# Attention and routed experts: the experts' first 24 tiles start before the last tokens are routed

### What is the reference?

```python
x = x + tanh(g_xattn) * attention(context, layernorm(x))
h = layernorm(x) * gamma + beta
shared_out = silu(h @ sw1.T) @ sw2.T
probs = softmax(h @ router_w.T); top = argmax(probs)
routed_out = silu(h @ ew1[top].T) @ ew2[top].T * max(probs)
x = x + tanh(g_ffn) * (shared_out + routed_out)
```

### What does the change do?

- DVE makes a first table during the last attention turns (`t` = 59 to 61), from the counts after quad 11: 24 tiles that are already full. After `t` = 62 and 63 and inside the first group (`k` = 5 to 8) it makes the second table, for the other tiles.
- The weights of eight experts are transposed in the attention loop at `t` = 58 to 64: in the empty `misc` slots (`WT_EARLY`) and, at `t` = 60, 61 and 62, one more each before `shift(t-1, 0)` (`WT_LATE`). ACT copies them instead of DVE. The ninth follows the loop.
- In the last turn `shift(63, 0)` goes ahead of `weigh(62)`.
- The experts' stage begins once the stores of quads 0 to 11 are in. Quads 14 and 15 are routed inside the first group: ranks of quad 14 at `k` = 0, transposes of `h` at 1, logits at 2, best logit and exponential at 3, rows at 4. POOL's outputs of the first pairs stand behind the last stores of `rows`.
- In the first group ACT also writes the first bf16 part (L1099 of the new file), which DVE made before.
- `keep_busy` after the attention, POOL's `carry` and the hardware loops are gone; SP reads rows for six pairs at once; 71 tiles are worked, so the last pair has one; POOL is signalled per tile.

The core of the diff, in pieces by engine. The turns at which weights are transposed:

```diff
+        WT_EARLY = {B - 6: 0, B - 4: 1, B - 3: 3, B - 2: 5, B: 7}
+        WT_LATE = {B - 4: 2, B - 3: 4, B - 2: 6}
```

SP:

```diff
+            sp.wait_ge(tables_ready, 1)
+            for k in range(PAYS):
+                sp.wait_ge(sorted_out[k], 16 * EARLY_Q)
+            load_pairs(0, 6)
+            load_pairs(6, 9)
             sp.wait_ge(pads_known, 1)
...
+            load_pairs(9, SLOTS)
+            sp.wait_ge(tables_ready, 2)
             for k in range(PAYS):
...
+                sp.wait_ge(sorted_late[k], 16 * (NQ - EARLY_Q))
             sp.wait_ge(pads_out, 16 * NE)
...
+            for lo in range(SLOTS, NT // 2, 6):
+                load_pairs(lo, lo + 6)
```

DVE in the attention loop, behind it, and in a group (the second `if first` block stands behind `combine`):

```diff
+                if t == B - 5:
+                    early_tiles()
+                if t == B - 4:
+                    early_sums()
+                    experts_of(0, EARLY, full_to)
+                if t == B - 3:
+                    rows_passed(EARLY, gap)
+                    early_rows()
+                if t == B - 2:
+                    count_done()
+                if t == B - 1:
+                    rest_bases()
...
+            read_ranks(NQ - 3, 7)
+            residual(B - 2)
+            aggregate(B - 2)
+            take_place(NQ - 3)
+            finish_rows(NQ - 3)
             normalise_tile(0, 0)
+            keep_last_wT()
+            normalise(B - 1)
             normalise_tile(0, 1)
+            residual(B - 1)
+            aggregate(B - 1)
             split(0, 0)
+            dve.wait_ge(logits_done, 1)
+            best_logit(NQ - 2, 7)
+            mark_equals(NQ - 2)
+            choose(NQ - 2)
...
+                    if first and k == 0:
+                        read_ranks(NQ - 2, 7)
+                        take_place(NQ - 2)
+                        finish_rows(NQ - 2)
+                    if first and k == 3:
+                        dve.wait_ge(logits_done, 2)
+                        best_logit(NQ - 1, 7)
+                        mark_equals(NQ - 1)
+                        choose(NQ - 1)
+                    if first and k == 4:
+                        read_ranks(NQ - 1, 7)
+                        nc.vector.tensor_copy(pad_row_i[:, 0:E], free_row[:, 0]).then_inc(pads_known, 1)
+                        take_place(NQ - 1)
+                        finish_rows(NQ - 1)
...
+                    if first and k == 5:
+                        count_left()
+                    if first and k == 6:
+                        left_sums()
+                    if first and k == 7:
+                        experts_of(EARLY, REST, left_to)
+                    if first and k == 8:
+                        rows_passed(REST, gap)
+                        rest_rows()
```

The two functions that make the second table's experts and rows, of which the first serves both tables:

```diff
+            def experts_of(lo, n, to):
+                step(nc.vector.tensor_tensor(cmp_t[:, 0:n], num[:, 0:n].unsqueeze(2).broadcast_to([P, n, E]),
+                                             to[:].unsqueeze(1).broadcast_to([P, n, E]), ALU.is_ge))
+                step(nc.vector.tensor_reduce(tile_f[:, 0:n], cmp_t[:, 0:n], AX.X, ALU.add))
+                step(nc.vector.tensor_scalar(tile_e[:, lo:lo + n], tile_f[:, 0:n], float(E - 1), None, ALU.min))
...
+            def rest_rows():
+                step(nc.vector.tensor_tensor(tile_f[:, 0:REST], tile_f[:, 0:REST], rest_base[:], ALU.add))
+                nc.vector.tensor_scalar(tile_row[:, EARLY:NT], tile_f[:, 0:REST], float(E * REGION), None, ALU.min).then_inc(tables_ready, 1)
```

ACT in a group, and PE behind the attention loop:

```diff
+                    if g == 0 and k == 1:
+                        make_h(NQ - 1, 0)
+                        make_h(NQ - 1, 1)
                     silus(g, k, experts[2 * k:2 * k + 2])
...
+                    if g == 0 and k == 1:
+                        copy_h(NQ - 1, 7)
+                    if g == 0 and k == 3:
+                        exp_logits(NQ - 1)
+                    if g == 0 and 5 <= k < 5 + E - SP_PADS:
+                        write_pad(SP_PADS + k - 5)
...
-            keep_busy(36, 7)
...
-            keep_busy(20, 7)
...
+            pe.wait_ge(max_ready, 2 * B)
+            transpose_weights(E, 0)
+            project(B - 2, ranks_of=NQ - 3)
+            weigh(B - 1)
+            pe.wait_ge(wT_copied, E)
+            transpose_tile(0, 0)
+            transpose_h(NQ - 2, 1)
+            project(B - 1)
```

More of the change, by code:

```diff
@@ L487, in _ @@
                     build_lists(b - 4)
-            for b in range(B - 4 * QB + 1, B - 3 * QB + 2):
+            for b in range(B - 4 * QB + 1, B - 3 * QB + 1):
                 store_rows(b)
@@ L865, in group @@
                         combine(g - 1, SLOTS - 1)
-            group(0, first=True)
-            with dve.Fori(0, NG - 2) as gi:
-                group(gi + 1)
-            group(NG - 1, last=True)
+                    if first and k == 5:
[7 more added lines that the diff above has]
+                        rest_rows()
+            for g in range(NG):
+                group(g, first=g == 0, last=g == NG - 1)
             combine(NG - 1, SLOTS - 1)
@@ L1051, in group @@
                         copy_tileT(g + 1, 0)
+                    if g == 0 and k == 1:
+                        make_h(NQ - 1, 0)
+                        make_h(NQ - 1, 1)
                     silus(g, k, experts[2 * k:2 * k + 2])
-            group(0)
-            with act.Fori(0, NG - 2) as gi:
-                group(gi + 1)
-            group(NG - 1, last=True)
+                    if g == 0 and k == 1:
[4 more added lines that the diff above has]
+                        write_pad(SP_PADS + k - 5)
+            for g in range(NG):
+                group(g, last=g == NG - 1)
         @block.tensor
@@ L1359, in first_layer @@
                     for h in range(3):
-                        ins = nc.tensor.matmul(PS[:, s, f * 2 * P:(f + 1) * 2 * P], W1T[:, E, f, :], hpart[:, s, h],
+                        w = tiles_in(n) * P
+                        ins = nc.tensor.matmul(PS[:, s, f * 2 * P:f * 2 * P + w], W1T[:, E, f, :], hpart[:, s, h, 0:w],
                                                start=h == 0, stop=h == 2)
                 ins.then_inc(zs_psum, 1)
-                for a in range(2):
+                for a in range(tiles_in(n)):
                     e = experts[a]
@@ L1405, in group @@
                         second_layer(g - 1, SLOTS - 1, before)
+                    if first and k == 1:
+                        pe.wait_ge(ranks_read, NQ - 1)
+                        transpose_h(NQ - 1, 7)
+                    if first and k == 2:
+                        pe.wait_ge(hT_copied, NQ)
+                        last_logits(7).then_inc(logits_done, 1)
+                    if first and k == 3:
+                        rank_rows(NQ - 1, 7).then_inc(ranks_psum, 1)
                 return experts[2 * SLOTS - 2:]
-            group(0, first=True)
-            with pe.Fori(0, NG - 2) as gi:
-                group(gi + 1)
-            second_layer(NG - 1, SLOTS - 1, group(NG - 1, last=True))
+            for g in range(NG):
+                spare = group(g, first=g == 0, last=g == NG - 1)
+            second_layer(NG - 1, SLOTS - 1, spare)
 NAMES = {"x": "x", "ctx": "ctx_1024", "mask": "mask_1x1xSxS2_ik0", "g_x": "g_xattn", "g_f": "g_ffn",
```

338 lines of the change are left out of this document (172 added, 166 removed).

### What did one profiled run look like?

The page is one execution under the profiler, slowest core; times in us unless marked ns, Lnnn a source line. Parts: engine busy times, 40 slices in busy tenths (PEclk is TensorE's granted clock), DMA queues, the critical chain, the costliest instruction groups (busy, mean ns, idle before and its releaser), DMA issues.

```text
span 556.6 us, 21887 instructions
## 1 busy us (share of the span) xinstructions
PE 526.2 (95%) x8249; PEld 438.7 (79%) x8249; DVE 439.7 (79%) x1270; ACT 306.7 (55%) x683; POOL 383.7 (69%) x864
## 2 busy tenths in 40 slices
PE   6899899999999999999999999999698999999991
PEld 2577687787888888888888888788547999999991
DVE  7687778888888998888777777777776888888871
ACT  3435455555565556657555556445206777777770
POOL 6367867777677786877868777767721777766774
PEclk9799989999999999999999999999688999999996
DMA  6925131021120211202101112000122332222110
GB/s 159 240 71 141 38 108 48 14 63 51 42 63 24 72 44 40 62 24 75 57 29 59 34 42 67 13 17 27 36 79 65 95 91 75 80 84 68 51 40 10
DMA packets 53605, 34.75 MB, mean 62 GB/s; under 512 B 6050, under 2 KB 50926, under 8 KB 53504
## 3 DMA queue, kind: packets, MB, share of 16 engines
q1 hardware_dynamic: 48000, 24.52, 16.5%
q0 software_dynamic: 4352, 8.53, 4.6%
q10 hardware_dynamic: 1152, 0.32, 0.2%
HBM read 24.22 MB, written 9.65 MB: 61 GB/s over the span
## 4 chain that ended last, share of the span: by engine, by line
PE 50%; issue 18%; POOL 16%; DVE 11%; ACT 2%; DMA 1%; POOLq 1%; ACTq 0%; DVEq 0%
PE PS L1155 12%; POOL out L508 9%; PE PS L1123 8%; PE PS L1106 8%; PE PS L1136 7%; PE PS L1093 5%; PE PS L1182 4%; DVE nm L609 3%; DVE rinv L617 2%; POOL rows L463 2%; PE PS L1114 1%; POOL carrier L498 1%; PE PS L1076 1%; ACT shared L942 1%; PE PS L1087 1%
## 5 line engine op out<-in xcount | busy, mean ns | idle before, releaser
L942 ACT ACTIVATE shared<-PS 104x768 f32<-104x768 f32 x128 | 103.7, 810 | 63.6 <-PE PS L1136 63.5
L609 DVE TENSOR_REDUCE nm<-PS 128x8 f32<-128x616 f32 x128 | 101.9, 796 | 27.5 <-PE PS L1106 21.2
L1123 PE MATMUL PS<-xT,kbd 32*104 32x128 f32 x1536 | 117.9, 285 | 0.4 <-ACT shared L942 0.4
L1106 PE MATMUL PS<-kbd,xT 32*128 32x308 f32 x512 | 102.6, 477 | 0.0
L508 POOL DMA_INDIRECT out<-res,tin x72 | 78.0, 1083 | 29.5 <-issue 29.5
L1123 PEld LDWEIGHTS PS<-xT,kbd 32*104 32x104 f32 x1536 | 90.8, 167 | 1.0 <-ACT shared L942 0.9
L617 DVE RECIPROCAL rinv<-PS 128x128 f32<-128x128 f32 x64 | 61.3, 957 | 24.9 <-PE PS L1155 24.0
L463 POOL DMA_INDIRECT rows<-X,pos_i x64 | 66.0, 1031 | 18.7 <-issue 8.4
L1136 PEld LDWEIGHTS PS<-moving,pairsel 128*104 128x104 bf16 x768 | 56.4, 128 | 15.1 <-issue 12.5
L1136 PE MATMUL PS<-moving,pairsel 128*104 128x128 bf16 x768 | 67.0, 224 | 0.0
L1093 PE MATMUL PS<-maskneg,identb 128*128 128x308 bf16 x256 | 55.2, 297 | 3.6 <-DVE nm L609 3.5
(11 more groups left out here) (205 smaller groups left out, 1099.3 us busy)
## 6 DMA issues: line engine op xcount, KB each, us to landing
ctxq<-in_ctx SPq DMA_DIRECT2D x32, 154.0 KB
tin<-rows SPq DMA_DIRECT2D x72, 66.0 KB, 2.0
X<-in_x SPq DMA_DIRECT2D x7, 512.0 KB, 6.7
ctxp<-in_ctx SPq DMA_DIRECT2D x16, 154.0 KB
ctxq<-in_ctx SPq DMA_DIRECT2D x16, 104.0 KB
ctxq<-in_ctx SPq DMA_DIRECT2D x16, 102.0 KB
out<-res,tin POOLq DMA_INDIRECT x72, 2.5
w2n<-in_ew SPq DMA_DIRECT2D x1, 1024.0 KB, 5.9
```

The lines of the kernel that those rows point to most:

```text
L609: nc.vector.tensor_reduce(nm[:, b % 2, 2 * u * GH:2 * (u + 1) * GH].rearrange("p (g i) -> p g i", g=2), PS[:, 0:2, 0:GK].rearrange("p g (i ...
L942: nc.scalar.activation(PT[:, b % 2, 2 * u:2 * u + 2, :], PS[0:CR, 2 + 2 * u:4 + 2 * u, 0:CH * P], ACT.Exp, scale=float(1.0 / np.sqrt(HD))) ...
L1106: ins = nc.tensor.matmul(PS[:, v, 0:GK].rearrange("p (i k) -> p i k", k=SK), xT[r, q % 2, j * P:(j + 1) * P], kbd[r, q % 2, j, :, 0:SK], s ...
L1123: nc.tensor.matmul(PS[0:CR, 2 + g, c * P:(c + 1) * P], kbd[r, q % 2, j].rearrange("p i k -> p (i k)")[:, c * CR:(c + 1) * CR], xT[r, q % 2 ...
```

### How fast was the old version?

| | us |
|---|---|
| median of 3 runs | 556.15 (555.52 to 556.51) |
| profiled execution | 558.42 |
| its span, first to last instruction | 556.6 |
| PE busy | 526.2 (95%) |
| DVE busy | 439.7 (79%) |
| POOL busy | 383.7 (69%) |
| ACT busy | 306.7 (55%) |

### What did the forecast say?

PE bounds attention and experts; the change targets the 35.3 us gap between them. Terms 391.0 + 10.6 + 48.5 + 77.9 + 13.3 = 541.3 span, 540.9 on the median, stated as 541 us; range 534 to 549.

### Did it help?

The kernel now needs 2.5% less time.

The changed kernel takes 542.01 us, the median of 4 runs (541.79 to 543.73), against 556.33 us of the kernel before beside it (555.52 to 558.54). The ratio is 0.9751 with a 95% interval of 0.9725 to 0.9778: faster, by 2.5%. The forecast was 541 us, its range 534 to 549. The profiled execution took 543.73 us, with a span of 541.7.

A forecast was written before the change was run, and what follows sets the result against it.

The forecast's parts named there:

- Term 1: Last attention turns to the end of batch 62's sums: 4.5 us added plus 0.54 for the moved shift, ending at 391.0.
- Longer by about 1.3 each: Sign expected in the changed profile: attention turns 60 to 62 each grow by about 1.3 us.
- Term 2: End of batch 62's sums to the first expert layer: 10.6 us, set by DVE's chain, starting at 401.6.
- Term 3: First twelve pairs: 40.6 us plus 7.0 for added work and 0.9 for half clock in the first two pairs, 48.5.
- the second table or its tiles come late: Rival, chance 0.20: DVE waits for pair 12's tiles, or late paddings delay pair 9; 544.5 to 551 us.
- if DVE idles on `tin` in the first group: Listed sign of error: DVE waiting for loaded tiles during the first twelve pairs would show the prediction wrong.
- Term 4: Pairs 12 to 35: 23 steps of 3.39 us, 77.9 us; POOL's late outputs caught up by about pair 24.
- Term 5: Pair 35's first layer to the span's end: 16.54 us less 3.2 (half a pair 1.7, POOL the rest), 13.3.
- The rival of the clock: Rival, chance 0.04: PE's clock stays low through the first group, twelve pairs give 23 us more, 564 us.
- the clock falls again after 407: Listed sign of error: PE's granted clock, expected at 1.0 from about 407, drops again later.
- More is hidden: Rival, chance 0.14: PE's first-group waits overlap better and early weight transposes are free; 532 to 537 us.
- it does nothing: Rival, chance 0.02: the experts' start needs tiles that only come with the last stores; 556 us.

The follow-up runs named there:

- the control: The changed kernel run again without an edit, on the same chip as the next three kernels: 542.85 us, ratio 0.9778.
- spreading the table: Changed kernel with the first table's pieces on DVE spread over one more attention turn: 542.54 us, ratio 0.9755.
- the fillers: Changed kernel with eleven `keep_busy` matmuls added in PE's two waits ahead of the first expert layer: 542.01 us, ratio 0.9762.
- The version with the hardware loop: Changed kernel with 72 tiles and POOL's stores in a hardware loop, one wait and small operation per pair: 546.39 us, ratio 0.9818.
- the first part on DVE: Changed kernel with DVE instead of ACT casting the first bf16 part in the first group: 543.83 us, ratio 0.9771.
- the version with both: Changed kernel with pair 9's loads ahead of paddings, second table a pair earlier, late weight sets behind the loop: 539.81 us, ratio 0.9716.

### Why was the prediction right, point by point?

The time was 1.0 us above the forecast, but not all five terms were as close: three were forecast too long by 2.8 us together, two too short by 3.2. That the sum came so near is in part luck.

| term | forecast | measured | error |
|---|---|---|---|
| end of batch 62's sums (w) | 391.0 | 389.03 | -1.97 |
| w to pair 0's first layer | 10.6 | 10.06 | -0.54 |
| first group | 48.5 | 49.33 | +0.83 |
| pairs 12 to 35 | 77.9 | 77.65 | -0.25 |
| pair 35's first layer to the end | 13.3 | 15.63 | +2.33 |
| sum | 541.3 | 541.7 | +0.40 |

**Term 1: mechanism right, size somewhat high.** From the maxima of turn 58 to w there are 40.86 us, 36.59 before: 4.27 more, of which 0.54 is the shift that was moved, so 3.73 where I took 4.5. The other 1.2 us are no merit of the change. In the profiled execution of before one turn near 70 us ran partly at the lower clock (0.86 granted from 66 to 78, 1.00 in the changed kernel's trace). That turn took 7.02 us against 5.47, and w came later by 1.2 to 1.4 us; I took that execution's times as they stood. It is chance: a repeat of the changed kernel, the control, has this turn with 6.96. By part: I priced the late sets at 0.6 each for ACT's copies plus 0.47 of PE. Both parts together cost 0.6 a set, in two turns of three. DVE's bundles came through only in turn 61, with 0.7 to 1.0 us (spreading the table). "Longer by about 1.3 each" was 0.86, 1.40 and 0.91.

**Term 2: right.** The chain of DVE that I placed step by step sets the link, with PE waiting 1.80 us for the first `xh` and 0.82 and 0.91 for `oT`; sets of weights in these waits cost nothing. At its very end PE was last, by some 0.3 us: DVE's split of pair 0 ended at 398.74, and PE came to the first layer at 399.09, since its logits ran at the half clock.

**Term 3: right in size, and the half clock came, but its price is not shown, and one of the waits I had put into a rival.** Pair 0's first layer took 1.49 us, and 0.83 in pair 1. Before, pair 0's took 1.12, so it was not wholly new either. The row decided rightly against the rule of the Trainium skill (TensorE: Matmul & The Clock Gate, section on why this matters for kernels), by which gaps of this size do no harm: the longest idle time of PE before it was 1.80 us, and in the control the clock fell again behind 1.26 and 0.68 us. That this costs 0.9 us of the path the fillers do not bear out: pair 1's first layer waited for DVE with them and without. Of the 8.7 us over twelve pairs at 3.38, pairs 0 to 4 have 4.15, the step 7 to 8 1.81, and the three behind it 2.34. I had 7.0 from placing DVE's, ACT's and PE's additions without any wait for a load, and 0.9 for the clock.

**The rival "the second table or its tiles come late": it happened, small.** I called the margin none and still gave it no term of the sum. DVE waited 1.91 us for pair 9 and 1.48 for pair 12. The price was not the sum of the waits: without either the first group is 47.36, with the wait for pair 9 alone removed 47.17, against 49.1 in the mean. So it was the wait for pair 9 that cost, about 1.9 us, and the one for pair 12 costs its length less 0.67. For pair 9 I had forecast a margin of 1.5 us (w+38.8 against w+40.3), from paddings of 1.0 each. DVE asked for it at 428.60 = w+39.6, 0.7 sooner, and it came at 430.51 = w+41.5, 2.7 later: the paddings began 0.9 later than placed (420.62 = w+31.6), took 0.7 more (5.67 for 5.0), and from their end to the tiles there were 4.2 us where I had 3.1. By my own list ("if DVE idles on `tin` in the first group") this step was wrong.

**Term 4: right.** 3.38 a pair. POOL's first output started at 426.34 = w+37.3, 18.7 us after DVE had begun that pair's last sum; by pair 15 the distance was down to the 1.14 us of the steady part, sooner than the pair 24 that I had.

**Term 5: mis-sized by 2.3 us.** I subtracted 3.2 from the 16.54 of before. The half pair is real: 1.9 us for a second tile, where I had 1.7. The other 1.5 I credited to POOL, and they are not there. With 72 tiles the last store ends 17.53 - 7.73 = 9.80 us behind pair 35's first layer, and before it was 16.54 - 6.38 = 10.16: `carry` and the two-tile signals were worth 0.4. (The version with the hardware loop has them again, and 17.95 - 7.70 = 10.25.) What holds the end is POOL's queue, which I left out: the last five stores (two of pair 33, two of 34, one of 35) follow each other at 1.29 us, and the last ends 3.6 us after DVE's last sum, where it was 3.9 before. And behind the last store there are 1.3 us more than before, which no row of before showed. -0.2, +1.1 and +1.3 make the error.

**The rival of the clock** that stays low through the first group did not come true: 1.00 from 412 on in this trace, in spite of waits of up to 1.9 us on DVE. But its sign, "the clock falls again after 407", showed in three of the thirteen traces with the change (the control, the first part on DVE, the hardware loop), each time behind the wait for pair 9, for about one pair and for 0.8 to 1.0 us. In the four kernels with loads or table moved that wait was gone or 0.20, and the clock stayed full; four traces are too few to show that moving them prevents the dip. **"More is hidden"** did not come, and **"it does nothing"** neither: the loads of the first 24 tiles waited for quad 11 alone.

From the profiled execution to the median I took 2.3 us off, and 1.7 were right.

### What carries over to other kernels?

When a stage is begun early on a part of its input, its saving is the gap (here 25 us) less what the moved work costs where it goes (here 3.7 in the loop and 8.7 in the first group). That price is set by bunching: place each moved piece and each transfer in the queue that issues it. Bookkeeping writes ahead of loads in the same queue (five at 1.1 us) cost the next stage about 2 us although they were small, and the remedy was to swap two lines.

Two edits that each take a wait away need not add up. Here moving the table filled the wait for pair 9 with table work, and moving the loads removed that wait; only the version with both tells, and in it the moved table had nothing left to fill.

One repeat is a small measure. The control's trace had a dip of the clock that made edits look about 1 us better in the first group; the same stretch in kernels whose edit lay elsewhere gave six more samples.

A forecast made against one profiled execution takes over that execution's accidents: compare the turns, not the time at which the loop ends.

### What did the hardware show that I had not expected?

Fillers on PE in a chain of short waits did not keep its clock. With eleven matmuls of 512 columns added, the half clock (1.2 GHz) appeared at 398.9 instead of 396 and lasted until pair 1 had ended; what the clock fell short of in all was the same, 3.4 us.

POOL's closing wait lasts 8.87 us in the kernel before and 10.16 to 10.22 us in every kernel with the change whose trace I read for it, from about 0.4 us ahead of the last store but one. Of the time behind the last store, 1.4 us pass until SP has seen all outputs land, before (551.6) and after (535.4) alike. The 4.9 us before and 6.1 us after that follow, until POOL's wait ends, are neither work nor transfer that the trace shows. Neither an operation between the stores nor a hardware loop around them explains the difference of 1.3.
